# Thirty-two more edge tiles of a relational layer counted densely instead of gathered

**Profile.** One profiled execution on the slowest core, in us unless ns is written; L12 is line 12 of the kernel. 1 busy time (PEld: TensorE's weight loads), 2 busy tenths in 40 slices (PEclk: granted clock), 3 DMA queues, 4 the chain that ended last, 5 costly groups with the idle time before them and its releaser, 6 DMA issues.

```text
span 5214.6 us, 67599 instructions
## 1 busy us (share of the span) xinstructions
PE 3832.9 (74%) x22089; PEld 2913.8 (56%) x22089; DVE 3190.3 (61%) x10274; ACT 1046.0 (20%) x2592; POOL 3643.2 (70%) x3885
## 2 busy tenths in 40 slices
PE   3889999665555556665666488879899999998444
PEld 3345555565555555555555455545566777777443
DVE  7998876676667677777777744444445444333232
ACT  5555543300001011111111201133011112221000
POOL 5355553677777777777777477757777777777776
PEclk7799999877877777778788799989899999999665
DMA  4234444555555555555555465657221211212222
GB/s 124 71 123 131 145 146 139 163 158 158 159 159 157 159 159 159 160 161 160 160 158 161 151 199 196 198 180 250 52 52 50 50 50 50 51 50 52 53 73 54
DMA packets 302698, 662.37 MB, mean 127 GB/s; under 512 B 70336, under 2 KB 152668, under 8 KB 292876
## 3 DMA queue, kind: packets, MB, share of 16 engines
q0 software_dynamic: 154640, 368.56, 25.8%
q1 hardware_dynamic: 145692, 288.55, 16.4%
q10 hardware_dynamic: 2016, 0.92, 0.1%
HBM read 544.36 MB, written 113.38 MB: 126 GB/s over the span
## 4 chain that ended last, share of the span: by engine, by line
POOL 45%; PE 26%; issue 16%; DVE 9%; ACT 2%; DMA 2%; SPq 1%; ACTq 0%; DVEq 0%; POOLq 0%
POOL rows L1540 37%; POOL third L1540 8%; PE ps L2731 5%; PE ps L2627 5%; PE ps L2639 4%; PE ps L2689 3%; PE ps L2716 3%; DVE tmp L2027 2%; PE ps L2576 1%; PE ps L2696 1%; DVE oneh L1936 1%; DVE turned_words L2028 1%; DVE rows L2028 1%; DMA rows<-tab_h,idx_src 1%; ACT h L1716 1%
## 5 line engine op out<-in xcount | busy, mean ns | idle before, releaser
L1540 POOL DMA_INDIRECT rows<-tab_rel,third x1187 | 1180.2, 994 | 361.6 <-issue 356.5
L1540 POOL DMA_INDIRECT rows<-tab_hp,idx_src x1120 | 1070.3, 956 | 345.0 <-issue 340.1
L1540 POOL DMA_INDIRECT rows<-tab_h,idx_src x790 | 774.9, 981 | 539.1 <-PE ps L2696 274.6
L2753 PE MATMUL ps<-third 128*128 128x128 f32 x3126 | 591.3, 348 | 713.8 <-DVE third L2055 713.8
L2753 PEld LDWEIGHTS ps<-third 128*128 128x128 f32 x3126 | 503.6, 245 | 792.3 <-DVE third L2055 792.2
L2731 PE MATMUL ps<-third,h 128*128 128x385 bf16 (+1 forms) x3626 | 746.0, 336 | 44.4 <-DMA h<-cnt_d 25.0
L2689 PE MATMUL ps<-oneh,rows 128*128 128x128 f32 x2374 | 390.2, 316 | 257.0 <-DMA rows<-tab_rel,third 157.0
L2689 PEld LDWEIGHTS ps<-oneh,rows 128*128 128x128 f32 x2374 | 341.6, 221 | 327.7 <-issue 206.5
L2731 PEld LDWEIGHTS ps<-third,h 128*128 128x128 bf16 x3626 | 352.4, 100 | 296.1 <-issue 31.7
L1540 POOL DMA_INDIRECT third<-tab_hp,idx_src x443 | 422.0, 953 | 135.0 <-issue 134.4
L2627 PE MATMUL ps<-third 128*128 128x408 f32 (+3 forms) x1368 | 484.4, 498 | 0.0
(11 more groups left out here) (304 smaller groups left out, 5548.5 us busy)
## 6 DMA issues: line engine op xcount, KB each, us to landing
third<-dst_flat SPq DMA_DIRECT2D x390, 256.0 KB, 3.5
cnt_d<-h SPq DMA_DIRECT2D x37, 1568.0 KB, 6.0
h<-cnt_d SPq DMA_DIRECT2D x37, 1568.0 KB
tab_rel<-third SPq DMA_DIRECT2D x49, 512.0 KB, 3.1
rows<-tab_rel,third POOLq DMA_INDIRECT x1187, 2.5
rows<-tab_hp,idx_src POOLq DMA_INDIRECT x1120
rows<-tab_h,idx_src POOLq DMA_INDIRECT x790
third<-tab_hp,idx_src POOLq DMA_INDIRECT x443
```

The lines of the kernel that those rows point to most:

```text
L1540: pool.indirect_dma_start(out=to[:, t, 0:n], out_offset=None, in_=table[:, :], in_offset=bass.IndirectOffsetOnAxis(ap=idx[:, col:col + 1], ...
L2753: last = pe.matmul(ps_t[sl][:, t * P:(t + 1) * P], onehT[:, sl, t * P:(t + 1) * P], pwin[:, st["v"] % 2, :], start=True, stop=True)
```

**Timings so far.**

- median of 3 runs: 5214.96 us
- the profiled execution: its own time: 5216.42 us
- the profiled execution: span of its trace: 5214.6 us
- PE busy: 3832.9 us (74%)
- GpSimd (POOL) busy: 3643.2 us (70%)
- VectorE (DVE) busy: 3190.3 us (61%)
- chain that ended last: POOL 45%, PE 26%, issue 16%, DVE 9%
- the 1,187 gathers from the relations' table: start at 3662.8 to 5203.5 us

**Reference program.**

```python
def _L3_gnn_ref(feat, weight, loop_weight, norm, src, dst, etypes):
    all_h = jnp.einsum('ni,rio->rno', feat, weight)      # 8 relations
    msg = all_h[etypes, src] * norm
    h = jax.ops.segment_sum(msg, dst, num_segments=feat.shape[0])
    return h + feat @ loop_weight
...
dst = jnp.minimum((6250 * jax.random.uniform(..., (200000,)) ** 2.0).astype(jnp.int32), 99999)
dst = dst[jnp.argsort(dst, stable=True)]
...
h = jnp.maximum(_layernorm(x, axis=-1), 0.0)
x = x + _L3_gnn_ref(h, L3_gnn_weight, L3_gnn_loop_weight, edge_weight1, src, dst, edge_type_8)
```

**Modification.** The last entry of `PACKS3` ends at tile 292 in place of 260: 32 more tiles are dense, each a pack of its own with window 3, and the bundles go from 29 to 35. The heads move with it: groups 73 to 101 in place of 65 to 93, so 289 groups in place of 297 take the path of the table. The divisor of the credit goes from 0.8 to 0.88; the charged costs were and are a tenth below the planned ones, so the last dense step falls in turn 216 of 297 before and in turn 231 of 289 after. `src_row3` moves from the end of `turned_words` into `key`, and the scratch rows of the key preparation, in layer 3, are laid out anew.

```diff
--- before.py
+++ after.py
@@ -31,11 +31,11 @@
 OFF_LOAD = 8
 BASE_LOAD = 8
 
-PACKS3 = ((4, 48, 2), (2, 96, 2), (3, 126, 3), (2, 180, 3), (1, 260, 3))
+PACKS3 = ((4, 48, 2), (2, 96, 2), (3, 126, 3), (2, 180, 3), (1, 292, 3))
 SLOTS3, NQ3 = 16, 3
 
 
-HEAD_END, HEAD_WIN, HEAD_SPAN, HEAD_BATCH = 94, 16, 11, 4
+HEAD_END, HEAD_WIN, HEAD_SPAN, HEAD_BATCH = 102, 16, 11, 4
 
 SPAN = 108
 
@@ -256,7 +256,7 @@
         assert NSR * P // 2 + npt + n_key // 2 <= 4 * CH * P
         iota_k = tmp_words[:, NSR * P // 2 + npt:NSR * P // 2 + npt + n_key // 2].bitcast(mybir.dt.int16)
 
-        turned_words = sb("turned_words", [P, max(2 * CH * P + nt3, NQS_TURNED * n_key // 2)])
+        turned_words = sb("turned_words", [P, max(2 * CH * P, NQS_TURNED * n_key // 2)])
         hT = turned_words[:, 0:2 * CH * P].rearrange("p (s e) -> p s e", s=2)
         hid = hT
         pair_words = [turned_words[:, k * n_key // 2:(k + 1) * n_key // 2] for k in range(NQS_TURNED)]
@@ -265,14 +265,14 @@
         assert at_pairs + (NQS - NQS_TURNED - 1) * n_key // 2 <= HP_FIRST * hp_words
         base_head = sb("base_head", [1, len(heads)], I32)
         sums_head = tmp_words[:, 0:2 * HEAD_BATCH * P].rearrange("p (s w) -> p s w", s=2)
-        src_row3 = turned_words[:, 2 * CH * P:2 * CH * P + nt3]
         col_node3 = sb("col_node3", [SLOTS3, len(bundles3)])
         base3_int = sb("base3_int", [1, len(bundles3)], I32)
         n_inside3 = sb("n_inside3", [P, 1])
         outside3 = sb("outside3", [1, 1], I32)
         key = sb("key", [P, npt])
 
-        key3 = key[:, 0:nth]
+        key3, src_row3 = key[:, 0:nth], key[:, nth:nth + nt3]
+        assert nth + nt3 <= npt
         rest0 = key[:, 0:2 * CH * P].rearrange("p (s b f) -> p s b f", s=2, f=P)
         wsum = sb("wsum", [BUNDLE, P + 2])
         gsum = sb("gsum", [P, P + 2])
@@ -1156,7 +1156,7 @@
             by_pack = [(r, i, c, m) for (i, (c, m)), r in zip(enumerate(chunks), chunk_at) if layer == 2 and r is not None]
             running, first_bundle = [], g_bundle_of[g0]
             self_steps = plan_late_self(layer) if layer in (1, 3) else iter(())
-            per_turn, credit = pack_cost / (ng - g0) / (0.8 if layer == 3 else 0.9 if layer == 1 else 1.0), 0.0
+            per_turn, credit = pack_cost / (ng - g0) / (0.88 if layer == 3 else 0.9 if layer == 1 else 1.0), 0.0
             if layer == 2:
                 keys3 = dict(rows=s_key3.up(), spread=s_key3T.up(), total=s_key3T.up(), heads=s_key3.up(4))
                 plan.append(("keys3", keys3))
@@ -2328,11 +2328,10 @@
         def vector_keys3_rows(dve):
             first_row, first_col = rows3()
             n_packs = len(packs3)
-            at = 6 * nt3
-            absolute = tmp_words[0:1, at:at + nt3]
+            absolute = tmp_words[0:1, nt3:2 * nt3]
             pack_abs, pack_off = (tmp_words[0:1, k * nt3:k * nt3 + n_packs] for k in (4, 5))
-            pack_far = tmp_words[0:1, at + nt3:at + nt3 + n_packs]
-            at_base = at + nt3 + n_packs
+            pack_far = tmp_words[0:1, 2 * nt3:2 * nt3 + n_packs]
+            at_base = 6 * nt3
             base = tmp_words[0:1, at_base:at_base + len(bundles3)]
             assert at_base + len(bundles3) + len(heads) <= 4 * CH * P
             dve.tensor_tensor(out=absolute.rearrange("p (g t) -> p g t", t=TPG),
```

**Forecast.** PE was taken to bound layer 4 until the dense steps end near 4955 us, with POOL waiting for its ten buffers; then 240 us of remaining gathers and 11 us to the end give 5206 us, range 5178 to 5229.

**Outcome.** The edit hardly moved the run time (-0.31%).

The changed kernel takes 5199.66 us (median of 9 runs, 5194.77 to 5202.58); the kernel before, run on the same chip, 5214.19 us. The ratio is 0.9969, with a 95% interval of 0.9960 to 0.9978: faster by 0.3%. The profiled execution has a span of 5193.9 us.

The account below looks back on a forecast made before the run.

Parts of the forecast that it names:

- Faster: Whole kernel: outcome of a time lower by over 0.2%, chance 0.43.
- The added work of PE: Layer 4's dense stretch: 32 tiles, six bundles, their product and 15 groups' scatters add 167 us, taken as 150.
- The lead of POOL: When layer 4's dense steps end, POOL is ten groups ahead; 48 groups remain at four times 1.25 us, 240 us.
- The 11 us of tail: End of layer 4: 11 us from the last gather to the kernel's end.
- the last step of its account: Layer 4: nearly all of the saved gather time, about 40 us, is given back as POOL waiting for PE.
- the two rates: POOL's gathers in layer 4: 1.32 us each up to 4800 us, 1.25 us each after it.
- The strongest way to the other side: PE in layer 4: its waits absorb nothing, all 167 us count, and the kernel ends at 5223 us.

**Why the prediction was right, and which part of its account was not.**

The prediction was 5206 us with a range of 5178 to 5229 us; measured were 5199.66 us against 5214.19 us before, ratio 0.9969 (0.9960 to 0.9978). Faster, to which it gave 0.43, came in.

**The main cause.** POOL issues one gather after the other up to 11 us before the end of layer 4, so the layer is as long as its gathers with their pauses and waits. 32 fewer, at 0.945 us and a pause of 0.305 us each, are 40.0 us. Of these 17.7 us came back because POOL now waits for PE's scatters to free its ten buffers, and 10.2 us because the gathers are held up longer in all beside VectorE's wide compares; 12.1 us stay. With PE's products of seven of the 35 bundles mostly left out, the waits vanished and the stretch of gathers shrank by 17.5 us, from 1528.6 to 1511.1 us; with all the work kept and the dense steps spread a little wider (0.92 in place of 0.88 as the divisor of the credit) it shrank by 16.9 us. So the first part is shown twice.

**The added work of PE** was put at 150 us up to the end of the dense steps: measured 142.5 us (1143.2 to 1285.7 us from the first gather). Summing rows per instruction to 167 us and taking off a tenth, for overlap and for waits that PE had to spare, came within 7.5 us. The tenth itself was a guess.

**The lead of POOL** was put at ten groups of four gathers when the dense steps end, and 48 groups, 240 us, behind them: at 4940 us POOL had issued 961 of 1155 gathers, PE had scattered 231 groups, so the lead was nine groups, and the last gather started 242.9 us later. The 11 us of tail were 11.2 us. Counted from the first gather of the kernel before, the measured parts end at 3662.8 + 1285.7 + 242.9 + 11.2 = 5202.6 us. That the sum is only 3.4 us off has some luck in it, as the 7.5 us too much for PE and some 3 us too little behind the dense steps partly cancel.

**What failed** is the last step of its account, that nearly all of the saved gather time is given back as POOL waiting for PE. 27.9 of the 40 us came back, but less than half of the 40 us, 17.7 us, as waiting. The 29.3 us that the waits list must be read less the 0.305 us pause that each gather has anyway. The other 10.2 us went to longer gathers: beside VectorE's wide compares they had 56.4 us of excess before and have 66.0 us now. The prediction had the two rates, 1.32 us for a gather in the dense stretch and 1.25 us after it, but counted the saved gathers at 1.25 us and asked neither for the cause nor for how many more gathers would fall into the dense stretch: 961 in place of 869. Each dense tile brings one wide compare on VectorE (292 in place of 260), and a gather that runs beside one can be held up. With divisor 0.92 and that compare cut to half its columns, so that the counts are incomplete, the gathers' busy time over 0.945 us each fell from 69.4 to 15.9 us, and the ratio to the kernel before was 0.9892 against 0.9949 with the whole compare. The sum came out close all the same, since it goes along PE up to the end of the dense steps and has gathers only behind them, where no compare runs: there the excess is 0.5 us for 194 gathers.

**The strongest way to the other side**, 5223 us if nothing of the 167 us added to PE were absorbed, did not come: 142.5 us were needed.

**The parts of the change.** The divisor alone, on 260 tiles, gives 1.0003 (0.9993 to 1.0012); the 32 tiles with the old divisor give 1.0133, for then POOL waits 125.6 us net; the new layout alone gives 0.9995 (0.9986 to 1.0005). So with tiles and divisor together a gain shows, and with neither alone; up to 7 us from the layout stay inside its interval. The medians differ by 14.5 us (by the ratio's interval 11.5 to 21 us), and 12.1 us of it are found in layer 4 of the two profiled executions. Where the rest lies is not shown.

The Trainium skill bears on the stretched gathers. Its page "SBUF — State Buffer", section "Who interferes with whom", says that VectorE in a two-port mode, which a `tensor_scalar` can enter, and GpSimd contend for a shared pair of ports, that whichever issues first has it for the whole instruction while the other is blocked, and that GpSimd needs port time to generate the descriptors of its own DMAs. The trace agrees as far as it reaches: a gather that began 0.27 us after a wide compare, and so overlapped its last 0.60 us, took 0.48 us longer than usual, and of the 254 gathers of the changed kernel that took over 1.0 us 226 end at one of two fixed distances, 0.12 or 0.82 us, behind the end of a wide compare, as if held until it is over. That it is the ports that hold them no run here shows. The page "VectorE: DVE Perf Modes", section "The perf-mode tier table", gives fp32 `tensor_scalar` in SBUF two elements a cycle. The trace agrees: 883 ns for 1176 columns and 579 ns for 588, so 0.52 ns a column, half of the 1.04 ns of a cycle at the page's 0.96 GHz.

**What to carry to other kernels.**

When work moves from an engine that issues gathers to one that multiplies, price both sides by turn and not by total. Here the gain was eaten up where PE's work for one turn took longer than POOL's, and the ten buffers between them only put that off. How widely the moved work is spread then matters as well as how much is moved (with the same tiles the ratios were 1.0133, 0.9969 and 0.9949 at the divisors 0.8, 0.88 and 0.92). Read a list of waits less the pause that the instruction would have had anyway, and ask of an operation that is slower in one stretch than in another what runs beside it there. Then change that neighbour alone.

**What the runs showed of the hardware that was not expected.**

An indirect gather issued by GpSimd takes 0.945 us undisturbed, and up to 1.7 us in layer 4 of the changed kernel (2.2 us with the divisor 0.92), where VectorE compares 784 or 1176 fp32 columns from SBUF to SBUF. The excess of the changed kernel is 68.7 us for 292 compares, 0.24 us each on average; with 392 or 588 columns it is 15.9 us, 0.05 us each, so much less than half. The compares themselves, first of the changed kernel and then of the one with the half compare (ns min/median/max):

```profile
...
L1983 DVE TENSOR_SCALAR third<-third,key x292: 672/883/1110, 3665.3 to 4915.3; 128x1176 f32<-128x1176 f32 x98, 128x784 f32<-128x784 f32 x48
...
```

```profile
...
L1983 DVE TENSOR_SCALAR third<-third,key x292: 466/579/791, 3673.8 to 4923.8; 128x588 f32<-128x588 f32 x98, 128x392 f32<-128x392 f32 x48
...
```

Half the columns take two thirds of the time and do a quarter of the harm.

The trace of the changed kernel shows which part of a gather is held up. Of the 254 gathers over 1.0 us, 110 end 0.12 us and 116 end 0.82 us after the end of a wide compare, to within 0.02 us, and they hold 63.8 of the 68.7 us. An undisturbed gather is 0.82 us from its end when it has run 0.13 us, and 0.12 us from it when it has run 0.82 us. So a gather is held at two points, 0.13 and 0.82 us after its start, until the compare is over. Here is one held at the second point: undisturbed it would have reached that point at 4467.15 us; the compare ends at 4467.31 us, and the gather 0.12 us later, at 4467.43 us.

```profile
...
4466.33 1.10 POOL L1540 DMA_INDIRECT rows<-tab_rel,third  x1 [0.30 <-issue]
...
4466.42 0.89 DVE L1983 TENSOR_SCALAR third<-third,key 128x1176 f32<-128x1176 f32 x1
...
```

A compare that has only just started does not hold a gather. In the changed kernel, of the points that fell into the first 0.2 us of a compare 2 of 89 were held, and of those later than 0.35 us after its start 230 of 234. The next gather, from the kernel with the divisor 0.92, fits this: it took its usual time. Its first point came 0.20 us after the compare's start, and its second when the compare was over.

```profile
...
4938.03 0.89 DVE L1983 TENSOR_SCALAR third<-third,key 128x1176 f32<-128x1176 f32 x1
4938.10 0.94 POOL L1540 DMA_INDIRECT rows<-tab_rel,third  x1 [0.30 <-issue]
...
```

This also says why the harm falls faster than the compare's time: a shorter compare meets fewer of these points and holds each for less. With divisor 0.92, 264 gathers took over 1.0 us with the whole compare and 104 with the half one. The one-hots of 128 columns hardly matter: 219 gathers of the changed kernel ran beside one and no wide compare, with an excess of 3.5 us in all. What a gather does at its two points no trace here shows.
